# A graph layer's first product in three f32r parts, split on GpSimd

### Which function is being tuned?

```python
edge_index = jnp.stack([src, dst])
x = x + _L0_gnn_ref(_layernorm(x, axis=-1), edge_index, edge_weight, ...)
x = x + _L0_ffn_ref(_layernorm(x, axis=-1)[None], ...)[0]

def _hconv(x, src, dst, ew, w1, b1, w2, b2, g, b):
    h = jax.nn.relu(x @ w1 + b1)          # the product that the change touches, for layer 1
    msg = ew[:, None] * h[src]
    agg = jax.ops.segment_sum(msg, dst, num_segments=x.shape[0])
    h = agg @ w2 + b2
    return jax.nn.relu(_bn(h, g, b))
```

### What does the change do?

The first layer's turned chunk `YT` is split on GpSimd into a high f32r part `YH` and a low part `YL`; `w1` is split likewise, its high part on ScalarE and its low part on VectorE, once. TensorE then makes each tile's product from three products (high by high, high by low, low by high), in place of one f32 product. GpSimd's work on the edges stands in pieces between the chunks' splits, and the 23 parameter loads that it issues stand behind them: `dst_f` less `group_min` follows chunk 4 (`I_INDEX - 1`), the high and low rows chunk 5, columns and windows chunk 6, the key rows chunk 7 (`I_SEG`), and the loads chunks 8, 9 and 10. ScalarE may overwrite `YT` once the split has been made, and no longer waits for the product.

```diff
+                YH, YL = ([sb(s, f"a_y{n}{i}", [P, KC, CH], f32r) for i in range(2)] for n in ("hi", "lo"))
+                w1h, w1l = (sb(s, f"a_w1_{n}", [P, KC, C], f32r) for n in ("hi", "lo"))
...
@@ GpSimd @@
-                        g.wait_ge(init, 6)
-                        g.dma_start(bo_sb[:, :], a["L0_ffn_bo"]).then_inc(par_in, 16)
...
                         g.tensor_copy(src_f[:, :, :], raw["src"][:, :, :]).then_inc(edge, 1)
                         g.wait_ge(dst_in, 16 * (n_index + bool(last_edges)))
                         g.tensor_copy(dst_f[:, :, :], raw["dst"][:, :, :]).then_inc(edge, 1)
+                        for c in range(NCH):
+                            nn = nodes(c)
+                            g.wait_ge(evac, c + 1)
+                            if c >= 2:
+                                g.wait_ge(prod, c - 1)
+                            g.tensor_copy(YH[c % 2][:, :, 0:nn], YT[c % 2][:, :, 0:nn]).then_inc(y_hi, 1)
+                            g.wait_ge(y_hi, c + 1)
+                            g.tensor_tensor(YL[c % 2][:, :, 0:nn], YT[c % 2][:, :, 0:nn],
+                                            YH[c % 2][:, :, 0:nn].bitcast(fp32), ALU.subtract).then_inc(y_lo, 1)
+                            if c == I_INDEX - 1:
...
+                            if c == I_SEG - 2:
...
+                            if c == I_SEG - 1:
...
+                            if c == I_SEG:
...
+                            if c == I_SEG + 1:
...
@@ ScalarE @@
+                        g.wait_ge(w1_in, 16)
+                        g.activation(w1h[:, :, :], w1[:, :, :], ACT.Copy).then_inc(w1_hi, 1)
...
                                 g.wait_ge(turned, c + 1)
                                 if c >= 2:
-                                    g.wait_ge(prod, c - 1)
+                                    g.wait_ge(y_lo, c - 1)
...
@@ VectorE @@
                             if i == 1:
+                                g.wait_ge(w1_hi, 1)
+                                g.tensor_tensor(w1l[:, :, :], w1[:, :, :], w1h[:, :, :].bitcast(fp32), ALU.subtract).then_inc(w1_lo, 1)
...
@@ TensorE @@
-                                g.wait_ge(evac, c + 1)
+                                g.wait_ge(y_lo, c + 1)
                                 if c == 0:
-                                    g.wait_ge(w1_in, 16)
+                                    g.wait_ge(w1_lo, 1)
...
+                                pairs = passes((YH[c % 2], YL[c % 2]), (w1h, w1l))
                                 for j, r in tiles(c):
-                                    for k in range(KC):
-                                        ins = g.matmul(pH[c % 2][0:r, j, :], YT[c % 2][:, k, j * P:j * P + r], w1[:, k, :],
-                                                       start=k == 0, stop=k == KC - 1)
+                                    for n, (x, w) in enumerate(pairs):
+                                        for k in range(KC):
+                                            ins = g.matmul(pH[c % 2][0:r, j, :], x[:, k, j * P:j * P + r], w[:, k, :],
+                                                           start=n == 0 and k == 0, stop=n == 2 and k == KC - 1)
                                 ins.then_inc(prod, 1)
```

More of the change, by code:

```diff
@@ L270, in first_layer @@
                 idx, edge, spans = sem("idx"), sem("edge"), sem("spans")
+                y_hi, y_lo, w1_hi, w1_lo = sem("a_y_hi"), sem("a_y_lo"), sem("a_w1_hi"), sem("a_w1_lo")
                 side_p = sem("side_p")
@@ L276, in first_layer @@
                 late = sem("late")
-                (SRC, DST, HIGH, HIGH_N, LOW, REL, SHIFT, COL, WINDOW, WINDOW_I, TILE_REL, KEY_HIGH, PAST, KEY_IN, KEY) = range(1, 16)
+                (SRC, DST, REL, HIGH, HIGH_N, LOW, SHIFT, COL, WINDOW, WINDOW_I, TILE_REL, KEY_HIGH, PAST, KEY_IN, KEY) = range(1, 16)
                 MIN, TILE_MIN, MAX, HIGH_I, GMIN, SEG, SEGC, GMAX, PAST_C, WIDE, FAR_MAX, WIDE_MAX = range(1, 13)
@@ L395, in _ @@
                         g.tensor_copy(dst_f[:, :, :], raw["dst"][:, :, :]).then_inc(edge, 1)
[L396 to L425, removed]
@@ L426, in _ @@
-                        g.wait_ge(edge, KEY_IN)
-                        g.tensor_tensor(key_row, key_row, past_row, ALU.add).then_inc(edge, 1)
+                        for c in range(NCH):
[8 more added lines that the diff above has]
+                            if c == I_INDEX - 1:
+                                g.wait_ge(idx, MAX)
+                                g.tensor_tensor(dst_f[:, :, :], dst_f[:, :, :], group_min[:, :].unsqueeze(2).broadcast_to([P, GB, GE]),
+                                                ALU.subtract).then_inc(edge, 1)
+                            if c == I_SEG - 2:
+                                g.wait_ge(idx, HIGH_I)
+                                g.tensor_copy(high_row, high_i).then_inc(edge, 1)
+                                g.wait_ge(edge, HIGH)
+                                g.tensor_scalar(low_row, high_row, float(P), None, ALU.mult).then_inc(edge, 1)
+                                g.wait_ge(edge, HIGH_N)
+                                g.tensor_tensor(low_row, low_row, src_f[:, 0:FB, :], ALU.subtract).then_inc(edge, 1)
+                            if c == I_SEG - 1:
+                                g.wait_ge(idx, SEGC)
+                                g.tensor_tensor(shift_c[:, :], group_min[:, 0:FB], low, ALU.subtract).then_inc(edge, 1)
+                                g.wait_ge(edge, SHIFT)
+                                g.tensor_tensor(col_row[:, :, :], dst_f[:, 0:FB, :], shift_c[:, :].unsqueeze(2).broadcast_to([P, FB, GE]),
+                                                ALU.add).then_inc(edge, 1)
+                                for b in range(FB):
+                                    ins = g.tensor_scalar(window_f[:, b * GT:(b + 1) * GT], tile_min[:, b * GT:(b + 1) * GT],
+                                                          low[:, b:b + 1], last[:, b:b + 1], ALU.subtract, ALU.min)
+                                ins.then_inc(edge, 1)
+                                g.wait_ge(edge, WINDOW)
+                                g.tensor_copy(window_i[:, :], window_f[:, :]).then_inc(edge, 1)
+                                g.tensor_tensor(by_tile[0], by_tile[1], window_f[:, :].unsqueeze(2).broadcast_to([P, FB * GT, P]),
+                                                ALU.subtract).then_inc(edge, 1)
+                            if c == I_SEG:
+                                for b in range(FB):
+                                    ins = g.tensor_scalar(key_row[:, b, :], high_row[:, b, :], win[:, b:b + 1], None, ALU.mult)
+                                ins.then_inc(edge, 1)
+                                g.wait_ge(edge, KEY_HIGH)
+                                for b in range(FB):
+                                    ins = g.tensor_scalar(past_row[:, b, :], rel_row[:, b, :], win[:, b:b + 1], -65536.0, ALU.is_ge, ALU.mult)
+                                ins.then_inc(edge, 1)
+                                g.tensor_tensor(key_row, key_row, rel_row[:, :, :], ALU.add).then_inc(edge, 1)
+                                g.wait_ge(edge, KEY_IN)
+                                g.tensor_tensor(key_row, key_row, past_row, ALU.add).then_inc(edge, 1)
+                            if c == I_SEG + 1:
+                                g.wait_ge(init, 6)
+                                g.dma_start(bo_sb[:, :], a["L0_ffn_bo"]).then_inc(par_in, 16)
+                                g.dma_start(br_col[0:NX, :], a["L0_ffn_br"].rearrange("(p n) -> p n", n=1)).then_inc(par_in, 16)
+                                g.dma_start(wr_raw[:, :, 0:NX], a["L0_ffn_Wr"].rearrange("(k p) n -> p k n", p=P)).then_inc(par_in, 16)
+                            if c == I_SEG + 2:
+                                for i, n in enumerate(conv_names):
+                                    g.dma_start(prow[2][KC * i:KC * (i + 1), :],
+                                                a[n].rearrange("(m p) -> m p", p=P)).then_inc(par_in, 16)
+                            if c == I_SEG + 3:
+                                for layer in range(2):
+                                    for i, n in enumerate(("g", "b", "be", "m", "v")):
+                                        w = NX * KC
+                                        g.dma_start(prow[layer][w * i:w * (i + 1), :],
+                                                    a[f"L0_ffn_{n}{layer + 1}"].rearrange("e (m p) -> (e m) p", p=P)).then_inc(par_in, 16)
```

### What did one profiled run look like?

One profiled execution on the slowest core, in us unless ns is written; L12 is line 12 of the kernel. 1 busy time (PEld: TensorE's weight loads), 2 busy tenths in 40 slices (PEclk: granted clock), 3 DMA queues, 4 the chain that ended last, 5 costly groups with the idle time before them and its releaser, 6 DMA issues. The chain is left out here.

```text
span 4768.4 us, 71525 instructions
## 1 busy us (share of the span) xinstructions
PE 4462.4 (94%) x25508; PEld 3719.4 (78%) x25508; DVE 2691.4 (56%) x6586; ACT 2431.2 (51%) x4198; POOL 2146.2 (45%) x2302
## 2 busy tenths in 40 slices
PE   7779999999999689999999996699999999999999
PEld 6668888777777578876677675588888888888888
DVE  7677776776434755322223224665666666666665
ACT  5766667875111744100000002677777777777776
POOL 4577776777776377777777776300000000000000
PEclk9889999999999899999999998799999999999999
DMA  5579887778664289877777764211111011011010
GB/s 179 173 241 308 283 290 260 238 256 289 223 226 147 91 283 314 306 270 250 242 246 255 256 227 134 67 36 26 28 36 28 27 36 29 25 36 36 19 30 16
DMA packets 546618, 770.23 MB, mean 162 GB/s; under 512 B 149720, under 2 KB 441411, under 8 KB 546262
## 3 DMA queue, kind: packets, MB, share of 16 engines
q1 hardware_dynamic: 328176, 382.01, 23.9%
q0 software_dynamic: 100944, 273.96, 18.0%
q10 hardware_dynamic: 117142, 109.65, 7.1%
HBM read 605.58 MB, written 147.26 MB: 158 GB/s over the span
## 5 line engine op out<-in xcount | busy, mean ns | idle before, releaser
L1107 PE MATMUL pf<-work 128*128 128x330 f32 (+4 forms) x3528 | 1194.2, 476 | 5.8 <-DMA work<-front 5.8
L1055 POOL DMA_INDIRECT wst<-h,src_col x1040 | 1003.2, 965 | 330.2 <-issue 307.4
L1107 PEld LDWEIGHTS pf<-work 128*128 128x128 f32 x3528 | 641.4, 190 | 306.6 <-issue 150.7
L2097 DVE TENSOR_TENSOR f_hl<-f_hf,f_hh 128x1024 fp32r<-128x1024 f32 (+1 forms) x400 | 479.6, 1199 | 636.7 <-ACT f_hf L1960 636.6
L1953 ACT ACTIVATE f_hh<-f_p,f_sh,f_sc 128x512 fp32r<-128x512 f32 (+1 forms) x800 | 571.7, 768 | 395.8 <-PE f_p L2195 394.5
L1274 ACT ACTIVATE ah<-agg 128x1024 fp32r<-128x1024 f32 (+1 forms) x50 | 51.8, 1037 | 1231.6 <-DVE agg L1421 1229.7
L1139 PEld LDWEIGHTS ps<-oh,wst 128*128 128x128 f32 x4160 | 526.3, 198 | 133.8 <-DMA wst<-h,src_col 62.1
L1139 PE MATMUL ps<-oh,wst 128*128 128x128 f32 x4160 | 545.3, 284 | 77.3 <-DMA wst<-h,src_col 62.8
L1960 ACT ACTIVATE f_hf<-f_p,f_sh,f_sc 128x512 f32<-128x512 f32 (+1 forms) x800 | 572.5, 775 | 0.0
L1055 POOL DMA_INDIRECT f_xr<-h,src_col x518 | 499.1, 963 | 162.2 <-issue 154.2
L1055 POOL DMA_INDIRECT f_u<-h,src_col x512 | 491.9, 961 | 165.8 <-issue 152.5
(11 more groups left out here) (287 smaller groups left out, 7579.1 us busy)
## 6 DMA issues: line engine op xcount, KB each, us to landing
work<-h SPq DMA_DIRECT2D x216, 512.0 KB
work<-front SPq DMA_DIRECT2D x50, 924.0 KB
front<-agg ACTq DMA_DIRECT2D x12, 3300.0 KB
work<-front SPq DMA_DIRECT2D x50, 756.0 KB
work<-front SPq DMA_DIRECT2D x50, 660.0 KB
work<-front SPq DMA_DIRECT2D x50, 580.0 KB
front<-agg ACTq DMA_DIRECT2D x8, 2600.0 KB
work<-front SPq DMA_DIRECT2D x25, 832.0 KB
```

The costliest lines, as they stand in the source:

```text
L1055: g.indirect_dma_start(G[t % R], None, h_dram[layer], bass.IndirectOffsetOnAxis(ap=src_col[:, col:col + 1], axis=0)).then_inc(ga[t % R], 16)
L1107: ins = g.matmul(pF[:, k, 0:count * w].rearrange("p (s c) -> p s c", c=w), HB[a % NBATCH][0:r, n, k * P:(k + 1) * P], x, start=b == 0, sto ...
L2097: g.tensor_tensor(hlo[l][q % 2][:, :, 0:nn], hf[l][:, :, 0:nn], hhi[l][q % 2][:, :, 0:nn].bitcast(fp32), ALU.subtract).then_inc(f_lo[l], 1)
```

### How fast was the old version?

| what | value |
|---|---|
| median time of 3 runs | 4770.38 us (4766.29 to 4772.42) |
| the profiled execution's time | 4770.21 us |
| its span | 4768.4 us |
| TensorE busy (matmul) over the span | 4462.4 us, 94% |
| TensorE busy from 20 to 30 us | 10.00 of 10 us, granted clock 1.00 |
| TensorE busy from 30 to 50 us | 8.04 of 20 us, granted clock 1.00 and then 0.60 |
| TensorE busy from 60 to 100 us | 40.00 of 40 us, granted clock 1.00 |
| TensorE busy from 140 to 150 us, and from 150 to 160 us | 10.00 and 4.49 us |
| turning one chunk, TensorE | 1.04 us |
| evicting one turned chunk, ScalarE | 1.02 us |
| GpSimd busy from 0 to 20 us, and from 70 to 150 us | 15.51 and 0.00 us |

### What did the forecast say?

The prediction took TensorE to bound most of the first layer, about the first 150 us. It summed 4770 + 23 (product) + 8 (later start) + 10 (edge work between splits) = 4811 us, range 4789 to 4834.

### Did it help?

Run time went up by 0.8%.

The changed kernel takes 4808.42 us (median; 4805.22 to 4811.80), the kernel before 4770.61 us (4766.29 to 4775.11) in the same comparison. The ratio is 1.008, with a 95% interval of 1.0069 to 1.0091: slower by 37.8 us. The profiled execution has a span of 4809.6 us.

A forecast was written before the change was run, and what follows sets the result against it.

The forecast's parts named there:

- The three-part product costs TensorE 1.2 us more per chunk, 23 us in all: First layer's product: 24 f32r matmuls at 202 ns, 4.9 us against f32's 3.62; plus 23 us over 18 to 20 chunks.
- strongest way to a faster kernel: First layer's matmuls run at about 110 ns, product 2.6 us, GpSimd's delays hide in index waits: 4755 us; faster 0.06.
- The start is 8 us later: Chunk 0: GpSimd issues edge loads, casts index arrays (3.8 us), then splits; first product near 25 us, not 16.41.
- waits for the edge indices absorb some of the delay: First layer: index waits that absorb the start delay could take some time off; no size given.
- The split of the weights adds nothing: Kernel start: ScalarE and VectorE split the weights during the load, adding nothing.
- The pieces of edge work between the splits cost 10 us: Chunks 4 to 7: 11.9 us key work and 5 to 6 us pieces delay splits, partly overlapping index waits; plus 10.
- GpSimd's 3.5 us hide under TensorE's period in the steady part: First layer's steady chunks: GpSimd's 1.1 us copy and 2.4 us subtraction hide under TensorE's 5.9 us period.
- a little that could be added: Contention of GpSimd with VectorE could add a little to the sum; no size given.
- The layer's loss reaches the end of the kernel nearly whole: Aggregation gathers what the first layer stores, so its later end (near 190 us) passes to the kernel's end nearly whole.
- 23 + 8 + 10 = 41: First layer's added us: three-part product 23, later first product 8, edge work between splits 10.

### Why the total came out right while one of its terms had the wrong sign

The main cause of the measured outcome is GpSimd's split of each turned chunk, which now stands between the eviction and the product, in the same queue as the edge work. It is shown by three kernels. With the three-part product alone and no split on GpSimd (the low part of the activations left out) the kernel was 8.9 us faster than before. With the splits kept and the f32 product put back it was as slow as the changed one (+34.7 against +37.8 us, within the uncertainty). With the splits kept but their 2.4 us subtraction left out (here too the low part was missing) it lost only 3.0 us.

Point by point:

- *The three-part product costs TensorE 1.2 us more per chunk, 23 us in all.* This step failed, and in its sign. The prediction divided a group's busy time, 317.3 us, by its 1568 matmuls and got 202 ns; the pace from start to start is 120 ns. The product takes 2.9 us a chunk and not 4.9, where f32 took 3.46 from its first matmul to the next turning. Alone it made the first layer 13.4 us shorter. The prediction had this possibility as its strongest way to a faster kernel (about 110 ns a matmul, 2.6 us a chunk, 4755 us). What did not hold in that way is that GpSimd's delays would hide.
- *The start is 8 us later.* Right: the first product began at 24.86 us and not 16.41, 8.45 us later. With the casts of the index arrays put behind chunk 1 (and two more changes that act later) it began at 19.29 us. The prediction had allowed that waits for the edge indices absorb some of the delay; at chunk 4 7.1 us of it were left.
- *The split of the weights adds nothing.* Right: with it and the three-part product alone the first product began at 16.00 us.
- *The pieces of edge work between the splits cost 10 us.* The mechanism was right in part and the term too small. From chunk 4's to chunk 13's product the changed kernel took 68.8 us and the one before 48.5, so 20.3 us more, although its products were the cheaper ones; another 3.3 us were lost from 13 to 15. The prediction looked at the long piece behind chunk 7 and at the smaller ones behind chunks 4 to 6, took part of them as hidden, and had no term for the 23 loads that GpSimd issues behind chunks 8 to 10; with these moved to SyncE, chunk 13 came 3.1 us earlier. GpSimd was full from 60 to 120 us (9.4 to 9.9 of each 10 us), so that not one long piece counts but the sum: when the key work of chunk 7 was set in four pieces, the delay only moved to chunk 11 and the time did not change beyond its uncertainty (+36.6 against +37.8 us).
- *GpSimd's 3.5 us hide under TensorE's period in the steady part.* They do in GpSimd's own row, but not in VectorE's. The steady chunk took 4.35 us with the split and 3.74 without, since a small VectorE operation of 0.17 us took up to 2.1 us, until a subtraction had ended. The 3.74 us were measured both without any split and with the subtraction alone left out. The prediction had named this contention as a little that could be added. It took back all that the cheaper product had given: 4.35 us against the 4.33 before.
- *The layer's loss reaches the end of the kernel nearly whole.* About so: 30.3 us at the first step of the aggregation (7.1 up to chunk 4, 20.3 to chunk 13, 3.3 to chunk 15, and 0.4 less behind it), 37.8 us at the end. The other 7.5 us arose later (33.2 us at the last step of the second aggregation, and 41.2 us in the two profiled spans). In the other runs the kernel's difference was 1.4 to 5.3 us above the layer's, too. No run isolates where this comes from, and it stays open.

So 23 + 8 + 10 = 41 came close to 37.8 by luck, because a cost that does not exist stood in for waits that were taken as too small, and for 7.5 us that arose outside the layer.

### What carries over to other kernels?

Take the rate of pipelined matmuls from the starts of successive ones in the timeline, not from a group's busy time over its count; the overlap is counted once in each group, here 202 ns against 120. Before a GpSimd operation is put on a chunk's path, add up all that its queue must do over the chunks around it, since shorter pieces do not help a full queue, and look at which small VectorE operations will fall beside it. Here a chunk that is 0.6 us cheaper (3.74 against 4.33 us) was bought with 3.5 us of splitting on GpSimd. With the loads on another queue, the casts later and the key work in pieces, 23 of the 37.8 us came back; with the subtraction left out, 35.

### What did the runs show of the hardware that was not expected?

- A VectorE operation of almost no work can take as long as what is left of GpSimd's subtraction: 128x4 elements took 2.06 us and not 0.17, and in the changed kernel one `tensor_tensor` of a single element took 2.18 us (134.75 us, line 644). VectorE's statistics (1.40 us for four) and its reads of PSUM (1.62 us for four) kept their lengths beside the same subtractions. From 160 us on the 128x4 operation took 1.2 and 0.2 us by turns, so that two chunks together took 8.7 us.
- Two f32r matmuls of 128x256 started every 0.24 us; two records of the f32 matmul, which are one matmul, took 0.43 us (16 records in 3.46 us, to the start of the next turning). Three f32r products are thus cheaper than one f32 product, 0.36 against 0.43 us.
- The longest wait was paid for again in the clock: after 9.11 us in which TensorE waited, the granted clock was 0.52 between 90 and 100 us, near its 1.2 GHz level, and the product took 5.3 us and not 2.9.
